# Feed-forward units over one or both token blocks, and weight placements issued by another engine

### What is the reference?

```python
x = x + attn(layernorm(x))         # time mix (RWKV-4): k, v, r projections 512 -> 512, recurrence over tokens,
                                   # layer norm with gain and bias, sigmoid gate, output projection
x = x + wkv(w, u, layernorm(x), context)    # second recurrence, keys from x, values from the context
g = einsum('th,ih->ti', layernorm(x), gate_w) * gate_s       # 512 -> 1408, ternary weights
u = einsum('th,ih->ti', layernorm(x), up_w) * up_s
x = x + einsum('ti,hi->th', silu(g) * u, down_w) * down_s    # 1408 -> 512
```

### What does the change do?

Four units of token block 0 and four of block 1 stay as they are. The other seven feature groups become joint units: a unit takes both token blocks, 256 columns, and the matmuls of the high and of the low part add up in the same half of a PSUM bank, so `silu` and `prod` read the bank, and `lows` and `sum` are left out for it. The tile z4 is laid out so that the two blocks lie side by side, and the rings of h, hh and hl hold pairs of blocks. The placements go from ScalarE to SyncE, in one list with the loads, and the load of `dsb` goes behind them. All step lists are reordered; of those the parts around the start of the feed-forward units are shown.

```diff
@@ -45,7 +45,10 @@
     NI = I // P
     PAIRS = C // 2
     NB = 6
-    UNIT_RING = 8
+    PAIR_RING = 4
+    EARLY = 4
+    JOINT = NI - EARLY
+    ITEMS = NI + EARLY
     PIECES = 4
     N_WEIGH = 3 * PIECES
     STAGES = 3
@@ -69,61 +72,53 @@
     PE_STEPS = steps("""
        ...
-        warm59.0 warm60.0 warm61.0 warm62.0 warm63.0 warm64.0 warm65.0 warm66.0 warm67.0 warm68.0 keys1.1
-        y0.1 warm69.0 warm70.0 warm71.0 warm72.0 warm73.0 warm74.0 warm75.0 warm76.0 warm77.0 warm78.0
-        warm79.0 warm80.0 warm81.0 zffn0.1 warm82.0 warm83.0 warm84.0 warm85.0 flag0.1 up0.1 up3.1 up1.1
-        up4.1 up6.1 res4_1.1 y1.1 up2.1 up7.1 up5.1 up9.1 zffn1.1 up10.1 down0.1 up8.1 up11.1 down1.1 up15.1
-        down2.1 up13.1 up14.1 up16.1 up12.1 up17.1 down3.1 up18.1 down4.1 up21.1 down5.1 up19.1 up20.1
-        down6.1 down7.1 down8.1 down9.1 down10.1 down11.1 down12.1 down13.1 down14.1 down15.1 down16.1
-        down17.1 down18.1 down19.1 down20.1 down21.1
        ...
+        warm36.0 warm37.0 warm38.0 warm39.0 warm40.0 warm41.0 warm42.0 warm43.0 res4_1.1 warm44.0 warm45.0
+        warm46.0 y0.1 warm47.0 warm48.0 warm49.0 warm50.0 warm51.0 warm52.0 warm53.0 warm54.0 warm55.0
+        warm56.0 warm57.0 warm58.0 warm59.0 warm60.0 zffn0.1 flag0.1 y1.1 up0.1 up2.1 up1.1 zffn1.1 up3.1
+        up7.1 up4.1 up5.1 up8.1 down0.1 up6.1 down2.1 up11.1 down4.1 down6.1 down8.1 down9.1 up13.1 down10.1
+        up12.1 up10.1 up14.1 up9.1 down12.1 down11.1 down13.1 down15.1 down14.1 down16.1 down17.1 down18.1
+        down20.1 down19.1 down21.1 down23.1 down25.1 down27.1 down29.1
         """)
     ACT_STEPS = steps("""
        ...
-        place4.1 weigh3.1 weigh4.1 bnorm3.0 anorm2.1 place6.1 anorm3.0 place5.1 rwa1.1 rwa0.1 xexp0.0
-        xexp1.0 tanh1.1 weigh5.1 weigh6.1 bnorm6.1 place7.1 xexp0.1 hold3_0.1 place8.1 weigh7.1 lnset0.1
-        weigh8.1 place9.1 xln0.1 xrec0.1 place10.1 anorm7.1 weigh9.1 xexp1.1 place11.1 weigh10.1 bnorm8.1
-        weigh11.1 zhigh0.1 hold3_1.1 hold4_0.1 xln1.1 lows0.1 xrec1.1 lows4.1 lows6.1 lows3.1 lows1.1
        ...
+        rwa0.1 rwa1.1 xexp1.0 weigh3.1 weigh4.1 xexp0.0 weigh5.1 weigh6.1 bnorm6.1 weigh7.1 xexp0.1 anorm7.1
+        hold3_0.1 xexp1.1 weigh8.1 xln0.1 xrec0.1 hold3_1.1 weigh9.1 weigh10.1 xln1.1 xrec1.1 weigh11.1
+        bnorm8.1 zhigh0.1 lows0.1 hold4_0.1 anorm9.1 hold4_1.1 zhigh1.1 lows2.1 lows3.1 lows1.1 silu0.1
         """)
     DVE_STEPS = steps("""
        ...
-        xinit0.1 xscan0.1 stat7.1 xfirst0.1 xpart0.1 aggr7.1 veps7.1 nmr7.1 xsq0.1 xfin0.1 stat8.1 aggr8.1
-        veps8.1 xin1.1 xinit1.1 nmr8.1 xscan1.1 weighmax0.1 zlow0.1 general0.1 xpart1.1 xsq1.1 xfin1.1
        ...
+        xkeep0.0 veps7.1 xinit0.1 xin0.1 nmr7.1 xscan0.1 xinit1.1 xfirst0.1 xin1.1 xpart0.1 xscan1.1 xsq0.1
+        xfin0.1 xpart1.1 stat8.1 aggr8.1 veps8.1 nmr8.1 xsq1.1 weighmax0.1 xfin1.1 general0.1 zlow0.1
+        stat9.1 aggr9.1 veps9.1 nmr9.1 zlow1.1 sum1.1 sum0.1 sum3.1 sum2.1 prod2.1 prod3.1 rest1.1 prod1.1
        ...
         """)
@@ -186,12 +181,12 @@
         xatt = mixv[OWN]
-        z4 = sb("z4", TB, C, 2, P, dt=F32R)
-        h = wk[:, :, :].rearrange("p c e -> p (c e)").rearrange("p (u s t) -> p u s t", u=UNIT_RING, s=2)
+        z4 = sb("z4", C, 2, T, dt=F32R)
+        h = wk[:, :, :].rearrange("p c e -> p (c e)").rearrange("p (q s t) -> p q s t", q=PAIR_RING, s=2)
         own_rows = wk[:, 0:TB, :]
-        hh, hl = sb("hh", UNIT_RING, P, dt=F32R), sb("hl", UNIT_RING, P, dt=F32R)
+        hh, hl = sb("hh", PAIR_RING, T, dt=F32R), sb("hl", PAIR_RING, T, dt=F32R)
         low_sums, inexact, general = sb("low_sums", N_WEIGH), sb("inexact", 1), sb("general", 1, dt=I32)
         spill = sb("spill", DOWN_ROWS * D, dt=U8)
         stage = [sb(f"stage{j}", DOWN_ROWS * D) for j in range(STAGES)]
@@ -208,7 +203,7 @@
         orders = {s: order for order in (PE_STEPS, ACT_STEPS, DVE_STEPS, POOL_STEPS) for s, _ in order}
-        done = {n: sem(f"{n}_done") for n in dict.fromkeys(kind(s) for s in orders) if n not in ("vecs", "vecexp", "lnset", "siluset", "place")}
+        done = {n: sem(f"{n}_done") for n in dict.fromkeys(kind(s) for s in orders) if n not in ("vecs", "vecexp", "lnset", "siluset")}
         x_in = [[sem(f"x_in{b}_{t}") for t in range(TB)] for b in range(CHUNKS)]
         ctx_in = [sem(f"ctx_in{b}") for b in range(CHUNKS)]
         w_in = {n: sem(f"{n}_in") for n in ("wr", "wk", "wv", "wo")}
@@ -258,7 +253,7 @@
                     "wkvrows": [turn_step(2, b, n)], "return": [("rwa", n)],
                     "res3_": [turn_step(3, b, n)] + [("hold3_", n)] * (b == OWN),
                     "res4_": [turn_step(4, b, n), ("hold4_", n)],
-                    "keys": [("xfront", n)], "base": [("xexp", n)], "zffn": [("zlow", n)], "up": [("sum", n)]}[s]
+                    "keys": [("xfront", n)], "base": [("xexp", n)], "zffn": [("zlow", n)], "up": [("prod" if len(blocks_of(n)) == 2 else "sum", n)]}[s]
         def need_drained(eng, b, s, n):
             at = uses.index(((s, n), b))
@@ -279,9 +274,30 @@
         def pair(p):
             return slice(2 * p, 2 * p + 2)
-        def ring(q):
-            return slice(2 * q % UNIT_RING, 2 * q % UNIT_RING + 2)
+        def blocks_of(i):
+            return (0,) if i < EARLY else (0, 1) if i < NI else (1,)
+        def unit_of(i):
+            return i if i < NI else i - NI
+        def pair_of(i):
+            return i // 2 if i < EARLY else i - EARLY // 2 if i < NI else EARLY // 2 + JOINT + (i - NI) // 2
+        def items_of(q):
+            return [i for i in range(ITEMS) if pair_of(i) == q]
+        def columns_of(i):
+            return slice(0, T) if len(blocks_of(i)) == 2 else slice(i % 2 * P, i % 2 * P + P) if i < EARLY else slice(
+                (i - NI) % 2 * P, (i - NI) % 2 * P + P)
+        def item_h(i, side):
+            return h[:, pair_of(i) % PAIR_RING, side, columns_of(i)]
         def own_block(t):
             return slice(t * P, (t + 1) * P)
@@ -325,6 +341,10 @@
                 if n >= STAGES:
                     sp.wait_ge(piece_in[n - STAGES], 16)
                 sp.dma_start(stage_view(n), sources[n // PIECES][:, piece_rows(n), :]).then_inc(staged[n], 16)
+            def place_piece(n):
+                sp.wait_ge(staged[n], 16)
+                sp.dma_start((gate, up, down)[n // PIECES][:, piece_rows(n), :].bitcast(F32), stage_view(n)).then_inc(piece_in[n], 16)
             load_x(PREFIX)
             sp.dma_start(vecs[:, :, :], vecs_in.rearrange("p (n c) -> p n c", c=C)).then_inc(vec_in, 16)
@@ -337,9 +357,13 @@
             load_ctx(PREFIX)
             load_ctx(OWN)
             sp.dma_start(fsc[:, :, :], ffn_scales.rearrange("p (n i) -> p n i", i=NI)).then_inc(fsc_in, 16)
+            for n in range(STAGES - 1):
+                load_piece(n)
+            for n in range(N_WEIGH):
+                place_piece(n)
+                if n + STAGES - 1 < N_WEIGH:
+                    load_piece(n + STAGES - 1)
             sp.dma_start(dsb[:, :], down_s.to_broadcast([P, D])).then_inc(dsb_in, 16)
-            for n in range(N_WEIGH):
-                load_piece(n)
             for t in range(TB):
                 after(sp, "oadd", t, OWN)
                 sp.dma_start(out[t * P:(t + 1) * P, :], xres[OWN][:, t, :]).then_inc(stored, 16)
@@ -527,22 +551,33 @@
                 name, i = kind(s), number(s)
                 if name == "up":
-                    t, u = divmod(i, NI)
+                    u = unit_of(i)
                     need_drained(pe, b, "up", i)
-                    if u == 0:
+                    for t in blocks_of(i):
                         after(pe, "zlow", t, b)
                     for side, w in enumerate((gate, up)):
                         for k in range(C):
-                            last = pe.matmul(paired(b, "up", i)[:, side, :], as_read(w[:, k, u * P:(u + 1) * P], exact),
-                                             as_read(z4[:, t, k, :, :].rearrange("p s t -> p (s t)"), exact),
-                                             start=(k == 0), stop=(k == C - 1))
+                            weights = as_read(w[:, k, u * P:(u + 1) * P], exact)
+                            if len(blocks_of(i)) == 2:
+                                for part in range(2):
+                                    last = pe.matmul(paired(b, "up", i)[:, side, :], weights, as_read(z4[:, k, part, :], exact),
+                                                     start=(k == 0 and part == 0), stop=(k == C - 1 and part == 1))
+                            else:
+                                last = pe.matmul(unit_parts(i)[:, side, :, :], weights,
+                                                 as_read(z4[:, k, :, own_block(blocks_of(i)[0])], exact),
+                                                 start=(k == 0), stop=(k == C - 1))
                     last.then_inc(done["up"], 1)
                 elif name == "down":
-                    t, u = divmod(i, NI)
-                    after(pe, "rest", i // 2, b)
```

(112 more changed lines are left out.)

### What does the profiler show before the change?

The page is one execution under the profiler, slowest core; times in us unless marked ns, Lnnn a source line. Parts: engine busy times, 40 slices in busy tenths (PEclk is TensorE's granted clock), DMA queues, the critical chain, the costliest instruction groups (busy, mean ns, idle before and its releaser), DMA issues.

```text
span 143.1 us, 2282 instructions; the slowest of 8 cores (139.4 to 143.1 us)
## 1 busy us (share of the span) xinstructions
PE 131.5 (92%) x762; PEld 111.6 (78%) x762; DVE 107.9 (75%) x249; ACT 93.5 (65%) x182; POOL 21.4 (15%) x42
## 2 busy tenths in 40 slices
PE   5999999998999999999999999489599999999980
PEld 5998888887888889448874548389499999999850
DVE  3806698999999999999379898147943765877942
ACT  3025807989896899984997336919742996776610
POOL 2202196020007400001920200101000100000000
PEclk9999999999999999998999999978968999999998
DMA  4699899992244698675692995993000000000022
GB/s 131 142 341 289 302 382 238 207 323 102 118 135 153 246 307 205 250 184 223 214 392 55 249 414 197 345 405 157 0 0 5 0 0 2 0 5 0 0 80 78
DMA packets 8974, 24.59 MB, mean 172 GB/s; under 512 B 1024, under 2 KB 2048, under 8 KB 8960
## 3 DMA queue, kind: packets, MB, share of 16 engines
q1 hardware_dynamic: 7232, 15.76, 37.6%
q10 hardware_dynamic: 1728, 8.65, 14.7%
HBM read 15.24 MB, written 0.52 MB: 110 GB/s over the span
## 4 chain that ended last, share of the span: by engine, by line
PE 72%; DMA 10%; issue 5%; ACT 5%; DVE 4%; POOL 1%; POOLq 0%; DVEq 0%; ACTq 0%
PE bank L433 22%; PE bank L536 16%; PE dacc L445 7%; PE bank L504 7%; PE dacc L544 7%; PE bank L482 5%; DMA t_down<-t_stage 5%; DMA t_up<-t_stage 5%; ACT t_spill L718 3%; PE bank L423 3%; PE bank L514 2%; DVE t_mixk L767 1%; PE bank L495 1%; ACT t_zt L604 1%; POOL t_rstd L378 1%
## 5 line engine op out<-in xcount | busy, mean ns | idle before, releaser
L445 PEld LDWEIGHTS dacc<-t_ident 128*128 128x128 f32 x172 | 23.1, 215 | 3.0 <-POOL t_minus_half L354 1.5
L445 PE MATMUL dacc<-t_ident 128*128 128x128 f32 x172 | 23.5, 298 | 1.5 <-POOL t_minus_half L354 1.5
L378 POOL TENSOR_TENSOR t_rstd<-t_veps,t_minus_half 128x2 f32<-128x2 f32 (+1 forms) x9 | 6.3, 705 | 76.3 <-DVE t_veps L808 76.3
L536 PE MATMUL bank<-t_z,t_gate 128*128 128x256 f32 x88 | 15.1, 296 | 1.8 <-issue 1.8
L433 PE MATMUL bank<-t_mixk,t_wk 128*128 128x256 f32 x64 | 14.3, 381 | 0.9 <-DVE t_mixk L767 0.9
L536 PEld LDWEIGHTS bank<-t_z,t_gate 128*128 128x128 f32 x88 | 13.2, 201 | 2.4 <-issue 1.9
L536 PE MATMUL bank<-t_z,t_up 128*128 128x256 f32 x88 | 14.9, 294 | 0.0
L504 PE MATMUL bank<-t_wo,t_mixk 128*128 128x512 f32 x32 | 14.3, 594 | 0.1
L433 PE MATMUL bank<-t_mixv,t_wv 128*128 128x256 f32 x64 | 14.3, 380 | 0.0
L433 PEld LDWEIGHTS bank<-t_mixk,t_wk 128*128 128x128 f32 x64 | 12.0, 190 | 2.8 <-issue 1.2
L433 PEld LDWEIGHTS bank<-t_mixv,t_wv 128*128 128x128 f32 x64 | 12.1, 190 | 1.6
(11 more groups left out here) (135 smaller groups left out, 255.6 us busy)
## 6 DMA issues: line engine op xcount, KB each, us to landing
t_stage<-in_gate_t SPq DMA_DIRECT2D x4, 704.0 KB, 12.4
t_gate<-t_stage ACTq DMA_DIRECT2D x4, 704.0 KB, 4.2
t_stage<-in_up_t SPq DMA_DIRECT2D x4, 704.0 KB, 5.9
t_up<-t_stage ACTq DMA_DIRECT2D x4, 704.0 KB, 5.9
t_stage<-in_down_t SPq DMA_DIRECT2D x3, 768.0 KB, 7.3
t_down<-t_stage ACTq DMA_DIRECT2D x3, 768.0 KB, 6.0
t_xres<-in_x SPq DMA_DIRECT2D x4, 256.0 KB, 7.1
t_wk<-in_wk_t SPq DMA_DIRECT2D x1, 1024.0 KB, 8.0
```

The costliest lines, as they stand in the source:

```text
L378: pool.tensor_tensor(rstd[b][:, ts], veps[b][:, ts], minus_half[:, ts], ALU.pow).then_inc(done["pow"], 1)
L445: pe.matmul(dacc[0][:, 0:P], ident[:, :], ident[:, :], start=True, stop=True).then_inc(done["warm"], 1)
L536: last = pe.matmul(paired(b, "up", i)[:, side, :], as_read(w[:, k, u * P:(u + 1) * P], exact), as_read(z4[:, t, k, :, :].rearrange("p s t ...
```

### How fast was the old version?

| | us |
|---|---|
| time, median of 3 runs (lowest to highest) | 145.53 (144.32 to 145.84) |
| profiled execution: its own time, and the span of its slowest core | 145.0, 143.1 |
| spans of the 8 cores | 139.4 to 143.1 |
| TensorE matmuls busy, share of the span | 131.5, 92% |
| VectorE busy | 107.9, 75% |
| ScalarE busy | 93.5, 65% |
| GpSimd busy | 21.4, 15% |
| TensorE's share of the chain of waits that ended last | 72% |
| DMA's share of that chain | 10% |

### Faster or slower?

Change in run time: -3.7%.

The changed kernel takes 140.31 us (median of 4 runs, 139.48 to 141.94) against 145.56 us (median of 4, 144.32 to 145.84): a ratio of 0.963 with a 95% interval of 0.957 to 0.969, or 5.25 us less.

The account below looks back on a forecast made before the run. TensorE was taken to bound the feed-forward part; 1.0 us after its start plus 1.9 ahead of it (3.3 + 2.4 - 2.9 - 0.9) gave 2.9 off 145.5: 142.7 us, range 140.7 to 145.6.

Parts of the forecast that it names:

- TensorE sets the pace of the units: Feed-forward part, 105.3 to 131.4 us: TensorE busy every microsecond, its work unchanged; lighter ScalarE and VectorE work brings almost nothing.
- 1.75 us of block 1's work leave the stretch of units: Feed-forward units: block 1's residual and sum move before the first unit, 1.75 us less; new normalisation gap 0.7; net 1.0.
- ScalarE's wait of 3.3 us for a piece goes: Ahead of the feed-forward start: SyncE issues the up piece once staged, so most of ScalarE's 3.32 us wait goes.
- The scan of block 1 leaves the place ahead of the start: Before the first unit: scan saves 2.4 us; 2.9 of block 0's sum shows, block 1's sum adds 0.9; branch stays.
- The strongest counter-case: SyncE's ordered list: last pieces land no earlier, 3.3 us stay, joint-unit gap 2 us: 147.1 us; chance of slower 0.12.

### Why was the prediction wrong?

The direction and most of the mechanism held; the predicted gain, 2.9 us, was little more than half of the measured 5.25 us.

The outcome has two main causes, and the forecast had only one of them. The first is that the feed-forward weights land earlier, since SyncE places each piece as soon as it is staged. With that part alone in the old kernel the time went from 145.29 to 140.15 us on one chip. The last placement was issued at 78.4 us instead of 96.88 us on core 7, and the 9.7 us that ScalarE had stood for pieces on that core were gone. Twelve tiny copies left in ScalarE's list in place of the placements gave little of it back (140.89 us, though on another chip), so it was for the most part not ScalarE's issuing time. The second cause is that 19 warm matmul steps, which had stood ahead of the first transposes, are gone from the start of the kernel. Put back into the changed kernel they cost 2.57 us on a chip where it ran at the low clock that it had in the measured result. There the rest of the change, placements and all, brought only 2.5 us (145.41 to 142.89 us); on a chip that kept the clock at its full level it brought 4.5 us (144.57 to 140.05 us). So at full clock the placements are the greater cause, with 5.1 us alone against 2.4 us for the shorter start alone, and at the low clock the shorter start is worth as much as all the rest.

The Trainium skill bears on the first cause. "DMA: Bandwidth & Descriptors", in its rules for kernel authors, says that spreading transfers over issuing engines brings no bandwidth and only saves issue time. On bandwidth the traces show nothing against it, as neither issuer was the faster throughout: from issue to landing a gate piece took a median of 4.1 us with ScalarE and 6.2 us with SyncE, an up piece 6.7 and 6.2 us, a down piece 5.6 and 5.5 us, on core 7. But the gain was more than issue time, as the copies show: what changed was when a piece was issued. The same page says, in its section on the anatomy of one DMA, that any wait on a semaphore is made by the issuing sequencer ahead of dispatch. With SyncE issuing, an up piece that was staged at 49.02 us was issued at 49.04, which fits. In ScalarE's list a piece had to wait for more than that: the one issued at 82.17 us, right behind a normalisation, had been staged since 74.44.

The steps of the prediction, one by one:

- "TensorE sets the pace of the units, joint units leave its work unchanged, lighter work on the other engines brings almost nothing": right. Between the first unit and the last down matmul lay 33.5 us before, on cores at full clock, and 32.6 us after; with one joint unit instead of seven in the changed kernel it was 33.2 to 33.4 us, so six joint units more bring 0.8 us at most, and most of that is a stall of 0.62 us that came from the order of the test.
- "1.75 us of block 1's work leave the stretch of units, a gap of 0.7 us comes in, net 1.0 us": right. The stretch shrank by 0.92 us, so what came in cost 0.8 us; TensorE stood for 0.34 us of it.
- "ScalarE's wait of 3.3 us for a piece goes": right in kind, too small. I took the longest wait of four on one core. Without them the stretch from the own block's output projection to the first unit went, on the slowest cores, from 29.94 us to 25.8 us with the placements alone, 4.1 us, and on core 4, which had the full clock in both profiles, from 29.31 to 25.81, 3.5 us. And the cores differed: their first units began between 100.0 and 105.3 us before and within 1.3 us of one another with the placements moved. The time is that of the slowest core, which had waited longest.
- "The scan of block 1 leaves the place ahead of the start, its sums and the residual come in, the branch of 1.28 us stays: 1.4 us back": right in sign, 0.8 us in size (26.60 us in the changed kernel against 25.8 us with the old lists). The branch did not stay in full: 0.40 us of it shows, and TensorE stood 0.56 us ahead of the first unit instead of 1.70, as the second block's sum now runs in that time.
- The step that failed, as it was not in the sum at all: the sum began at the wait for the piece, past 80 us, and put what the diff does at the front at nothing. The first transposes stood behind 33 warm steps until 11.05 us on core 3 though their rows were ready at 7.85; the change leaves 14. With the 33 put back the changed kernel took 142.89 us against 140.32 us on the same chip, so the term is 2.57 us. With it the forecast would have been 140.1 us.
- Not in the sum either: the clock took back part of the gain. In all runs of the changed kernel the mean granted clock was 0.97; from 41 to 52 us it was 0.81, where the kernel before had the full level, and the 32 matmuls of the second chunk's v projection, in that stretch, took 8.58 us on its slowest core, where they took 7.12 us at the full level. The kernel before had 0.81 too on its core 7, from 65.8 to 80.9 us, so only the difference counts. The changed kernel with 33 warm steps took 140.05 us on a chip that kept the clock full and 142.89 us on one that did not.

That 140.1 us comes so near the measured 140.31 is in part luck. The terms that were in the sum, 2.9 us together, brought 4.5 us on the chip that kept the clock and 2.5 us on the one that did not: the wait was sized too small, and the clock, which was left out, took it back.

The strongest counter-case, that SyncE's strict order would make the last pieces land no earlier, did not come: in the changed kernel the last piece landed at 76.5 us on core 7 instead of 99.8. The terms don't add up to one sum across chips: placements alone bring 5.1 us and the front alone 2.4 us, both together 6.3 us, on one chip at nearly full clock; on the third chip both bring 3.7 us, and the joint units and new lists 1.4 us more. On the first of these the changed kernel with one joint unit took 139.85 us, 0.9 us more than the old kernel with both parts, so what the new lists bring depends on the chip. What the placements alone are worth on the third chip was not tried, nor the changed kernel itself on a chip that keeps the clock.

### What carries over to other kernels?

When a transfer starts depends on the list that its issue stands in: put it on an engine whose list has nothing else to wait for, and read the gain from the issue times and from all waits for landed data on every core, not from the longest wait on one. Read the whole diff against the whole chain, the start included: filler work placed ahead of real work on an in-order engine is on the path as soon as its data is ready before the filler ends. And compare two kernels on one chip: one and the same kernel took 140.05 and 142.89 us on two chips.

### What did the runs show of the hardware?

- The same kernel can get a different clock on another chip: the changed kernel with 33 warm steps had a mean granted clock of 0.99 in all four runs on one and 0.97 in all six on another, and took 140.05 and 142.89 us. Whether it is the chip or the hour was not tried. The kernel before took 145.3, 144.6 and 145.4 us on the three chips of the experiments, so its time hardly told them apart.
- The share of 0.81 did not last as long as the load: in the changed kernel it held from 39.2 to 54.4 us on core 7, and from 56 to 60 us the clock was full with TensorE busy throughout.
- The old list of units ran in 33.5 to 33.7 us on some cores and in 35.0 to 35.2 us on others: in 20 of 48 core profiles (the kernel before and the five runs that kept its lists) the stretch was some 1.5 us longer, and in each of these 20 the granted clock was 0.5, the 1.2 GHz level, for 3.4 us that began within 1.6 us of the first unit. TensorE had stood idle for 1.66 to 2.08 us right ahead of the first unit in all 48. In the 40 core profiles with the new list up to the first unit it had stood for 0.56 to 0.61 us, and the clock never fell there, whether with seven joint units or with one. On core 3 of the kernel before the slow matmuls are the first ones of the stretch, 40 in 6.49 us where core 7 took 4.99:

```profile
103.96 6.49 PE bank L536 x40
```

That the shorter idle time is why the new lists avoid this wasn't tried; 28 of the 48 had the longer one too and kept the clock. It matters for the metric, as one such core is enough to set it: it is the greater part of the 1.43 us between the changed kernel and the old one with both parts on the chip where they ran side by side.
